# Folding a depthwise convolution into its projection: four shifted products on TensorE in place of taps on VectorE

**Profiler page.** How to read it: one execution, slowest core, us unless ns; L and a number is a source line. 1 busy time by engine, 2 the same in 40 slices (tenths; PEclk the granted TensorE clock), 3 DMA queues, 4 the chain that set the end, 5 groups by cost and what they waited for, 6 DMA issues and landing times. The chain is left out here.

```text
span 477.5 us, 8965 instructions
## 1 busy us (share of the span) xinstructions
PE 380.8 (80%) x2247; PEld 269.6 (56%) x2248; DVE 294.0 (62%) x835; ACT 253.4 (53%) x597; POOL 250.6 (52%) x249
## 2 busy tenths in 40 slices
PE   2989659999990499598888888887999399999930
PEld 2746659999990233132222222266468299899930
DVE  6768114444441777989999999988581134344413
ACT  5453326655560668756676666757442065466510
POOL 3478715545543202667777777730777334455534
PEclk9989969999996599879999999997699799999985
DMA  7612724687734000000000000000114636767617
GB/s 231 202 52 74 241 56 118 186 222 200 197 117 157 22 0 0 0 1 1 0 0 0 0 0 0 0 1 2 50 58 130 199 87 189 198 180 203 190 35 234
DMA packets 38909, 45.76 MB, mean 96 GB/s; under 512 B 6194, under 2 KB 23368, under 8 KB 38880
## 3 DMA queue, kind: packets, MB, share of 16 engines
q1 hardware_dynamic: 34192, 36.94, 28.3%
q0 software_dynamic: 4544, 8.47, 5.0%
q10 hardware_dynamic: 144, 0.00, 0.0%
HBM read 34.82 MB, written 11.49 MB: 97 GB/s over the span
## 5 line engine op out<-in xcount | busy, mean ns | idle before, releaser
L604 ACT ACTIVATE place<-bank,place 128x128 f32<-128x128 f32 x312 | 89.2, 369 | 92.6 <-PE bank L1152 92.6
L456 POOL DMA_INDIRECT back<-slot_y,slot_x x78 | 76.7, 984 | 93.9 <-DVE slot_y L899 79.1
L495 POOL TENSOR_TENSOR place<-place 128x512 f32<-128x512 f32 x64 | 81.3, 1270 | 32.4 <-DVE place L1023 32.2
L445 POOL DMA_INDIRECT slots<-rows,slot x64 | 67.3, 1052 | 48.4 <-DVE rows L827 30.2
L1152 PE MATMUL bank<-place 128*128 128x128 f32 x624 | 85.7, 283 | 0.0
L1167 PE MATMUL bank<-wproj,place 128*128 x624 | 83.4, 277 | 1.8 <-issue 0.9
L1023 DVE TENSOR_TENSOR_SCAN place<-bank,place 128x512 f32<-128x512 f32 x64 | 80.6, 1260 | 0.1
L1152 PEld LDWEIGHTS bank<-place 128*128 128x128 f32 x624 | 78.9, 199 | 0.5 <-DVE place L887 0.4
L1167 PEld LDWEIGHTS bank<-wproj,place 128*128 128x128 f32 x624 | 75.8, 192 | 3.2 <-issue 3.0
L1273 PE MATMUL bank<-place,ident 128*128 128x512 f32 x128 | 67.8, 611 | 1.6 <-POOL place L495 1.6
L702 ACT ACTIVATE bank<-back_sb,a_neg 128x512 f32<-128x512 f32 x64 | 44.3, 692 | 35.9 <-DVE place L1023 35.9
(11 more groups left out here) (147 smaller groups left out, 456.6 us busy)
## 6 DMA issues: line engine op xcount, KB each, us to landing
place<-in_L_ffn_Wfc_b_dram SPq DMA_DIRECT2D x78, 258.0 KB, 3.3
slot_x<-slots SPq DMA_DIRECT2D x78, 65.0 KB, 2.9
back_sb<-back SPq DMA_DIRECT2D x8, 512.0 KB, 6.1
back<-slot_y,slot_x POOLq DMA_INDIRECT x78, 3.3
slots<-pad_rows SPq DMA_DIRECT2D x16, 65.0 KB, 2.0
xres<-_attn_hidden_states_dram SPq DMA_DIRECT2D x4, 256.0 KB, 3.9
slots<-rows,slot POOLq DMA_INDIRECT x64, 2.6
out_dram<-xres SPq DMA_DIRECT2D x4, 256.0 KB, 2.4
```

Of the source, the lines that this page charges most:

```text
L445: pool.indirect_dma_start(out=slots_dram[:, :], out_offset=bass.IndirectOffsetOnAxis(ap=slot[:, k, t:t + 1], axis=0), in_=rows[:, k, t, :] ...
L456: pool.indirect_dma_start(out=back_dram[:, :], out_offset=bass.IndirectOffsetOnAxis(ap=slot_x[:, r, ID:ID + 1].bitcast(I32), axis=0), in_= ...
L495: pool.tensor_tensor(seen[:, c, :], state[:, c, :], c_sb[:, c, :], ALU.mult).then_inc(seen_ok, 1)
L604: ins = nc.scalar.activation(slot_h[:, r % NEAR, h, :], bank[FC_BANK[r % NEAR]][:, h * P:(h + 1) * P], ACT.Gelu_apprx_tanh, bias=slot_w[:, ...
```

**Old kernel.**

| | before |
|---|---|
| time, median of 3 (lowest to highest) | 478.34 us (477.74 to 479.65) |
| the profiled execution: its time, its span | 479.26 us, 477.5 us |
| TensorE products, busy | 380.8 us (80%) |
| TensorE weight loads, busy | 269.6 us (56%) |
| VectorE busy | 294.0 us (62%) |
| ScalarE busy | 253.4 us (53%) |
| GpSimd busy | 250.6 us (52%) |

**Computes.**

```python
xz = jnp.transpose(hidden_states @ W_in, (0, 2, 1))
x, z = jnp.split(xz, 2, axis=1)                  # 128 channels each, 2048 positions
x = gelu(dwconv_same(x, K_x, b_x))               # 4 taps per channel, padding 1 left, 2 right
z = gelu(dwconv_same(z, K_z, b_z))
dt, Bm, Cm = split(x @ W_xproj, [8, 24])         # 8 + 16 + 16 columns
delta = softplus(dt @ W_dt + b_dt)
y = selective_scan(x, delta, -exp(A_log), Bm, Cm, D)   # 16 states
return concat([y, z]) @ W_out
```

**Change tried.** The x half is treated as the z half was. Its taps are loaded to all partitions, `w_conv` holds the folded weights of both halves, `conv_x` runs four shifted products per chunk into PSUM, and the gelu reads PSUM and writes `u`. The copy to `xp` and the taps on VectorE go. The order of the calls on TensorE and ScalarE changes with it; `x4`, `v` and the scan stay as they were.

```diff
-        taps_x = sb("taps_x", [P, TAPS])
+        taps_x = sb("taps_x", [P, D * TAPS])
-        w_conv = sb("w_conv", [P, TAPS, D])
+        w_conv = sb("w_conv", [P, 2, TAPS, D])
...
 # ScalarE
-                    nc.scalar.activation(u[:, c * CH:(c + 1) * CH], u[:, c * CH:(c + 1) * CH], ACT.Gelu,
+                    nc.scalar.activation(u[:, c * CH:(c + 1) * CH], bank[6 + c % 2][:, :], ACT.Gelu,
                                          bias=vec[:, B_X:B_X + 1]).then_inc(u_ok, 1)
...
                 turn(1, 1)
-                copy_xp(0)
                 apply(1, 3)
                 turn(1, 2)
-                copy_xp(1)
+                gelu_u(0)
                 turn(1, 3)
-                copy_xp(2)
-                copy_xp(3)
-                gelu_u(0)
+                gelu_u(1)
                 copy_low(0)
                 copy_high(0)
-                gelu_u(1)
+                gelu_u(2)
                 copy_low(1)
                 copy_high(1)
                 soft_abs(0)
-                copy_z(0)
-                gelu_u(2)
+                gelu_u(3)
+                soft_exp(0)
                 copy_low(2)
                 copy_high(2)
                 soft_abs(1)
-                gelu_u(3)
-                soft_exp(0)
+                soft_exp(1)
                 copy_low(3)
                 copy_high(3)
-                soft_exp(1)
+                copy_z(0)
                 soft_abs(2)
...
 # VectorE, once, among the weights of the first stage
-                for k in range(TAPS):
-                    nc.vector.tensor_tensor(w_conv[:, k, :], w_in[:, D:2 * D],
-                                            taps_z[:, :].rearrange("p (d k) -> p d k", k=TAPS)[:, :, k], ALU.mult)
+                for half, taps in enumerate((taps_x, taps_z)):
+                    for k in range(TAPS):
+                        nc.vector.tensor_tensor(w_conv[:, half, k, :], w_in[:, half * D:(half + 1) * D],
+                                                taps[:, :].rearrange("p (d k) -> p d k", k=TAPS)[:, :, k], ALU.mult)
...
 # VectorE, Mamba: tap() and convolve_x() are gone
-                convolve_x(0)
-                convolve_x(1)
-                convolve_x(2)
                 split(0)
-                convolve_x(3)
                 split(1)
-                convolve_x(4)
                 split(2)
...
 # TensorE
-                def project_x(c):
-                    pe.wait_ge(xT_ok, NCH + c + 1)
+                def conv_x(c):
+                    pe.wait_ge(xT_ok, NCH + min(c + 2, NCH))
                     if c >= 2:
-                        pe.wait_ge(xp_ok, c - 1)
-                    nc.tensor.matmul(bank[6 + c % 2][:, :], w_in[:, 0:D], xT[:, LEFT + c * CH:LEFT + (c + 1) * CH],
-                                     start=True, stop=True).then_inc(xp_ps, 1)
...
+                        pe.wait_ge(u_ok, c - 1)
+                    for k in range(TAPS):
+                        ins = nc.tensor.matmul(bank[6 + c % 2][:, :], w_conv[:, 0, k, :], xT[:, c * CH + k:c * CH + k + CH],
+                                               start=(k == 0), stop=(k == TAPS - 1))
+                    ins.then_inc(x_conv, 1)
...
                 pe.wait_ge(m_w, 1)
-                project_x(0)
                 turn(1, 2)
-                project_x(1)
+                conv_x(0)
                 turn(1, 3)
-                project_x(2)
-                project_x(3)
-                conv_z(0, 0)
-                conv_z(0, 1)
+                conv_x(1)
+                conv_x(2)
                 x4(0)
-                conv_z(0, 2)
+                conv_z(0, (0, 1))
                 v(0)
-                conv_z(0, 3)
+                conv_x(3)
                 x4(1)
-                conv_z(1, 0)
+                conv_z(0, (2, 3))
                 v(1)
-                conv_z(1, 1)
                 x4(2)
-                conv_z(1, 2)
+                conv_z(1, (0,))
                 v(2)
                 x4(3)
-                conv_z(1, 3)
+                conv_z(1, (1,))
                 v(3)
+                conv_z(1, (2, 3))
                 for c in range(2, NCH):
-                    for k in range(TAPS):
-                        conv_z(c, k)
+                    conv_z(c)
```

More of the change, by code:

```diff
@@ L245, in macaron @@
         a_neg_ok = sem("a_neg_ok")
-        xp_ps = sem("xp_ps")
-        xp_ok = sem("xp_ok")
-        taps_done = sem("taps_done")
         x_conv = sem("x_conv")
@@ L345, in _ @@
             sp.dma_start(w_in[:, :], W_in).then_inc(w_mamba, 16)
-            sp.dma_start(taps_x[:, :], K_x.rearrange("d i k -> d (i k)")).then_inc(w_mamba, 16)
+            sp.dma_start(taps_x[:, :], K_x.rearrange("(o d) i k -> o (d i k)", o=1).to_broadcast([P, D * TAPS])).then_inc(w_mamba, 16)
             sp.dma_start(taps_z[:, :], K_z.rearrange("(o d) i k -> o (d i k)", o=1).to_broadcast([P, D * TAPS])).then_inc(w_mamba, 16)
@@ L924, in mamba @@
                 layer_norm(1, lambda q: add_back(0, q))
[L926 to L949, removed]
                 def split(c):
@@ L1180, in mamba, with conv_z @@
             def mamba():
-                def project_x(c):
-                    pe.wait_ge(xT_ok, NCH + c + 1)
+                def conv_x(c):
+                    pe.wait_ge(xT_ok, NCH + min(c + 2, NCH))
                     if c >= 2:
-                        pe.wait_ge(xp_ok, c - 1)
-                    nc.tensor.matmul(bank[6 + c % 2][:, :], w_in[:, 0:D], xT[:, LEFT + c * CH:LEFT + (c + 1) * CH],
-                                     start=True, stop=True).then_inc(xp_ps, 1)
[L1188 to L1196, removed]
+                        pe.wait_ge(u_ok, c - 1)
[3 more added lines that the diff above has]
+                    ins.then_inc(x_conv, 1)
+                def conv_z(c, ks=range(TAPS)):
+                    if 0 in ks and c >= 2:
+                        pe.wait_ge(z_conv, c - 1)
+                    for k in ks:
+                        ins = nc.tensor.matmul(bank[2 + c % 2][:, :], w_conv[:, 1, k, :], xT[:, c * CH + k:c * CH + k + CH],
+                                               start=(k == 0), stop=(k == TAPS - 1))
+                    if TAPS - 1 in ks:
                         ins.then_inc(z_ps, 1)
@@ L1208, in v @@
                     pe.wait_ge(low_ok, c + 1)
-                    if c >= 2:
-                        pe.wait_ge(xp_ok, NCH)
                     nc.tensor.matmul(bank[V_BANK[c]][:, :], w_dt9[:, :], dt_low[:, c * CH:(c + 1) * CH],
```

**Outcome.** Slower: a run takes 1.9% more time than it did.

The kernel became slower: 488.55 us (median of 4, 486.43 to 490.01) against 479.0 us for the kernel before in the same comparison, a ratio of 1.0194 with a 95% interval of 1.0140 to 1.0247. The profiled execution took 489.28 us, with a span of 487.5 us, 10.0 us more than before.

A forecast was written before the change was run, and what follows sets the result against it. The prediction took TensorE's longer run of products, ending with the z products, to set the first scan: 7 us later, less 0.8 us at the scan's start, +6.2 us, giving 484.5 us, range 481.5 to 487.5.

The forecast's parts named there:

- the sum's extent: The forecast's sum: the first scan 7 us later, less 0.8 us in the scan's first steps, +6.2 us in all.
- the 12 added fp32 products on TensorE: Mamba stage: 16 x products in place of 4 were to cost TensorE 12 x 0.89 = 10.7 us.
- The step on what sets the first scan: Ahead of the scan: z products end about 205 us, then z copy, table load, decay; first scan 207.7 instead of 200.76 us.
- slack in front of the first scan: Before the change: first decay could be ready by about 198 us, first scan starts at 200.76 us, about 3 us slack.
- The step on the start of the scan: First scan steps: TensorE coming straight out of products may be spared part of the slow steps, an estimated 0.8 us.

**Why the prediction got the direction right and the size too small.**

The forecast was 484.5 us, 6.2 us more than before, in a range of 481.5 to 487.5 us. The kernel took 488.55 us against 479.0 us, ratio 1.0194 (1.0140 to 1.0247): slower, as forecast, but above the range. The step that failed for the size is the sum's extent: it counted only the way to the start of the scan, and had no term for the four added weight products on VectorE in the first stage or for anything else outside the Mamba stage. In the profiled pair 3.6 of the 10.0 us lie outside it.

**The main cause is the 12 added fp32 products on TensorE, as predicted.** With one product per x chunk in place of four, and all else as after the change, the kernel took 477.12 us, 11.4 us less; the stretch from the Mamba layer's first transpose to the eighth of the scan's steps fell from 60.79 to 51.08 us. With the kernel before and each x projection issued four times, it took 490.46 us against 478.42, and the same stretch rose from 54.35 to 63.91 us. So the products are worth 9.6 to 9.7 us there, against 12 x 0.89 = 10.7 us of TensorE. What all the rest of the change earned in the stage (no taps on VectorE, no copies to `xp`, the new order) is the difference between the kernel before and the kernel with one product per chunk: 54.35 - 51.08 = 3.3 us. 9.7 - 3.3 = 6.4 us is what the stage lost; the forecast for it was 6.2.

**The step on what sets the first scan was wrong, though its size came out, by luck.** It was predicted that the end of the z products, with the last z copy, a table load of 1.28 us and a decay behind it, would become the last thing ahead of the first scan, 7 us later than before. The first scan did come 7.2 us later (counted from the first transpose), but along the other chain: from the last v product, whose result the softplus takes, through the softplus on ScalarE and the delta sums on VectorE. From that product's start to the first scan it is 13.22 us in all four traces with the new stage (the kernel after and three variants of it), and 13.73 us in the two with the old one (the kernel before and its variant with repeated projections), wherever the product itself falls. With 6 z products left out behind it, TensorE's z products ended 4.7 us earlier and the first decay was ready 2.0 us earlier, and the first scan stayed (48.04 us against 47.74; all counted from the first transpose). What the 12 products do is push the last v product back: 34.5 us after the first transpose instead of 26.8. The forecast took 3 us off the products' cost as slack in front of the first scan; the chain that counts had no such slack, but the rest of the change earned it 3.3 us. After the change both chains end within 0.7 us of each other, so the wrong one gave nearly the right number.

**The step on the start of the scan had the size right, and its reason is not borne out.** A TensorE that came straight out of products was forecast to give back about 0.8 us of low clock there. The delay did fall from 9.13 us at the first scan step to 8.34 us at the fifth and the eighth, 0.8 us less: one long step, of 2.53 us, instead of two. But with one product per x chunk TensorE paused just as briefly behind its z products and the first two broadcasts of the scan (1.07 us, against 1.06 after the change), and two steps were long, as before the change: 13.84 us from the first step to the eighth in both. With the x projections repeated it paused 3.28 us, as before the change, and one step was long (13.04 us; 13.05 after the change). The shorter start goes with the 12 added products, not with the short pause; what brings it about stays open.

**The four weight products on VectorE, which the sum left out, cost about 1.1 us.** They stand ahead of a long copy on VectorE (2.28 us), and the GpSimd scatter issue beside that work ends only after the copy. The copy ended at 43.71 us instead of 42.48, and the scatter chain, which the first expert tile waits for, issued its last piece at 61.50 us instead of 60.37. The mixture's products on TensorE then begin 1.12 us later (65.95 us instead of 64.83) and its last ones 1.07 us later (143.51 instead of 142.44). In three traces with these products in the first stage the last issue starts at 60.87 to 61.50 us; in three without them at 59.45 to 60.37. With the x half's weight products moved to the start of the Mamba layer, and all else as after, the last issue started at 59.45 us and the kernel took 485.69 us, ratio 1.0124 (1.0081 to 1.0166); of the 2.05 us at that issue some 0.9 are an earlier start of VectorE's weight work in that execution. The wider load of the taps was kept there, so it is not the cause. Nor is it the long issue's place as the 18th of 32: in the second mixture, where VectorE has no weight work, every issue of the same chain took 0.96 to 1.50 us.

The Trainium skill, in "SBUF — State Buffer", section "Who interferes with whom", says that a VectorE instruction in a two-port mode, which a copy can enter, and a GpSimd instruction block each other fully, and that the one that issues first holds the shared ports for its whole length. The traces agree in that the issue ends 0.12 to 0.99 us after the copy in all six; they do not bear out the order, as the issue is recorded to start 0.31 to 2.24 us ahead of the copy (GpSimd's spans are rough). The Trainium skill says in the same section that a two-input product has no two-port mode, but contends with GpSimd's reads where both its inputs lie in SBUF. No hold is seen there: with the x half's weight products moved away, an issue beside the four that remained took 0.96 us, and in the second mixture of the kernel before one beside two-input additions took 1.02 us. That it is the copy and not its neighbours rests on this timing alone; no run took the copy away or shows the mode that it runs in, and in the kernel after the issue began 2.23 us ahead of the copy and an undisturbed one takes 0.97 us, so what held it until then stays open.

**What stays open:** of the profiled pair's 10.0 us, 6.4 lie in the stage, 1.1 in the scatter, 0.8 between the scatter and the first transpose, and 1.7 behind the eighth scan step, where both kernels have the same code. Without the last two, 2.5 us together, the time would have stayed inside the range (479.0 + 7.5 = 486.5 us). The 0.8 us are a step of the layer norm on VectorE (`shift`) that took 0.94 us instead of 0.16 and held back the first normed rows. It took 0.94 us in three of the six traces, among them that of the kernel before with the x projections repeated, so it does not go with the change; what stretches it wasn't settled. The 1.7 us arise among the expert tiles of the second mixture: from its last scatter issue to its last write-back it took 85.62 us before, 88.05 after, 86.19 to 87.87 in the others. Behind the eighth scan step the kernel before took 262.90 us, and with the x projections repeated (same code there) 264.00; the others took 263.57 to 264.56, and 13 executions of the kernel before ran from 476.37 to 480.27 us. So much of the 1.7 us may be scatter between executions, but with one trace per kernel that isn't shown. The repeated projections also cost 12.0 us in the median, where their stage shows 9.6; the profiled execution was the fastest of its four. Whether a part of these differences follows from the delay itself wasn't settled.

**What to carry to other kernels.**

Folding a depthwise convolution into a projection trades vector taps for whole matrix products: here 12 x 0.89 us on TensorE against 3.3 us earned elsewhere, and it lost, as TensorE was already fed almost without a break. Before pricing a longer engine, mark each chain into the next stage and its slack; here two ended within 0.7 us of each other, and leaving out the end of one, which moved nothing, told which was last. Work that fits an engine's idle time is free only if nothing behind it on that engine holds up a neighbour: look at what the added instructions push back. And a sum that stops at the stage of the change leaves out what the change does elsewhere: here 1.1 us came from weights prepared long before.

**What the runs showed of the hardware that was not expected.**

A GpSimd issue of an indirect transfer took 0.97 us as a rule. One of them in each of six traces, beside the weight work on VectorE, took 2.71 to 5.48 us and ended 0.12 to 0.99 us after a 2.28 us copy of bf16 there; with four products fewer ahead of that copy, the copy and the whole rest of the scatter chain came earlier. And TensorE's lower clock (1.2 GHz) at the start of the stage, behind transposes that followed 17 us without products, did not rise at once with dense work: the first four x products took 5.45 us after the change, where four at the higher clock (2.4 GHz) took some 3.5 us.
